# When the rings of gathered rows are filled, in a four-layer graph network on one core

### What does this kernel compute?

```python
# layer 0: three hops
for k in range(1, 4):
    z = segment_sum(edge_weight[:, None] * z[dst], src)
    y = y + z @ weights[k]
# layers 1 and 2: attention over incoming edges (src -> row, dst -> segment)
ex = exp(e - segment_max(e, dst)[dst]); a = ex / segment_sum(ex, dst)[dst]
agg = segment_sum(a[..., None] * values[src], dst)
# layer 3: the softmax runs over an edge's source, the sum over its destination
scores = einsum('ehd,ehd->eh', q[src], k[dest]) / sqrt(D)
weights = exp(scores - segment_max(scores, src)[src]) / segment_sum(exp(...), src)[src]
agg = segment_sum(v[src] * weights[..., None], dest)
```

### What was edited?

In the hops the wait on `summed` holds from the fourth group on (`n >= 3`) and no longer only from the seventeenth; its formula is the same. In layer 3 the wait on `scored` holds from the fifth group on. In layers 1 and 2 a group behind number `fill` (4 in layer 1, 7 in layer 2) waits, until the ring is full, for `scored` of `n - fill` groups; from there on the wait on `weighed` is as before.

```diff
@@ hop, GpSimd
             for n in range(GU):
                 s = n % RING
-                if n >= RING:
+                if n >= 3:
 
                     pool.wait_ge(summed, n - RING + 2 + NBLK // G + SLOTS)
                     pool.sem_inc(running, 1)
@@ softmax_pass
     hots = lag + 2
+    fill = 4 if loops is None else 7
     ring = lag + 1 if values_at is not None else RING if ringed else 4
@@ softmax_pass, GpSimd
             for n in range(GU if ringed else GROUPS):
                 s = n % ring
-                if n >= ring:
+                if n >= ring or ringed and n >= 4:
 
                     pool.wait_ge(weighed if at else scored, n - ring + 1 + (NBLK // G if ringed else 0))
                     pool.sem_inc(running, 1)
+                elif at and n > fill:
+
+                    pool.wait_ge(scored, n - fill)
+                    pool.sem_inc(running, 1)
                 for g in range(G):
```

### What does the profiler show before the change?

The page is one execution under the profiler, slowest core; times in us unless marked ns, Lnnn a source line. Parts: engine busy times, 40 slices in busy tenths (PEclk is TensorE's granted clock), DMA queues, the critical chain, the costliest instruction groups (busy, mean ns, idle before and its releaser), DMA issues. The chain is left out here.

```text
span 9746.6 us, 169378 instructions
## 1 busy us (share of the span) xinstructions
PE 6405.6 (66%) x37679; PEld 5585.7 (57%) x37680; DVE 6537.9 (67%) x22687; ACT 2118.4 (22%) x6216; POOL 6993.5 (72%) x7417
## 2 busy tenths in 40 slices
PE   7777655547776666639404677767776688876666
PEld 5666544436665566534204666556665588866665
DVE  7555566668777777736305888877777566667777
ACT  5222100001111111112101222232222222223333
POOL 7777777767777777777776777447775577757775
PEclk7555555556555567669756888889999655567777
DMA  0000011121112111134303333222222411123333
GB/s 25 2 2 2 18 53 53 53 61 53 52 53 59 53 53 53 53 76 148 98 2 89 104 104 104 83 50 56 55 55 51 102 54 53 53 69 108 108 108 98
DMA packets 436020, 614.60 MB, mean 63 GB/s; under 512 B 176561, under 2 KB 312069, under 8 KB 435109
## 3 DMA queue, kind: packets, MB, share of 16 engines
q0 software_dynamic: 257024, 486.93, 18.9%
q1 hardware_dynamic: 178305, 119.49, 4.3%
q10 hardware_dynamic: 292, 3.41, 0.1%
HBM read 520.17 MB, written 89.19 MB: 63 GB/s over the span
## 5 line engine op out<-in xcount | busy, mean ns | idle before, releaser
L1149 PE MATMUL hop_sums<-hop_rows,hop_weighted 128*128 x4992 | 1164.7, 407 | 1039.4 <-SPq L1285 692.2
L1098 POOL DMA_INDIRECT hop_rows<-hops,k_src_gather x1568 | 1483.6, 946 | 486.9 <-issue 467.6
L1149 PEld LDWEIGHTS hop_sums<-hop_rows,hop_weighted 128*128 128x128 f32 x4992 | 1000.6, 298 | 1146.2 <-issue 1145.6
L1470 POOL DMA_INDIRECT l_pass_rows<-left_table,k_dst_other x832 | 795.5, 956 | 430.4 <-issue 245.4
L1965 POOL DMA_INDIRECT l_weigh_rows<-row_table,l_weigh_ring x832 | 789.8, 949 | 309.9 <-issue 218.3
L1470 POOL DMA_INDIRECT l_pass_rows<-key_table,k_src_gather x784 | 744.9, 950 | 370.9 <-issue 233.9
L1470 POOL DMA_INDIRECT l_pass_rows<-related,k_dst_typed x832 | 788.7, 948 | 308.9 <-issue 241.8
L728 POOL DMA_INDIRECT src_sorted<-src_scatter_records,src_scatter_places x784 | 753.2, 961 | 260.5 <-issue 190.4
L1320 POOL DMA_INDIRECT dst_sorted<-rec,dst_places x768 | 753.9, 982 | 233.9 <-issue 233.9
L1098 POOL DMA_INDIRECT hop_rows<-in_x,k_src_gather x784 | 741.6, 946 | 248.1 <-issue 233.6
L1183 DVE TENSOR_SCALAR hop_weighted<-k_numbers,k_src_place,src_weight 128x128 f32<-128x128 f32 x2496 | 850.6, 403 | 13.6 <-issue 8.4
(11 more groups left out here) (468 smaller groups left out, 16953.6 us busy)
## 6 DMA issues: line engine op xcount, KB each, us to landing
related<-l_tables_rows SPq DMA_DIRECT2D x50, 1024.0 KB
hop_rows<-hops,k_src_gather POOLq DMA_INDIRECT x1568
l_pass_rows<-related,k_dst_typed POOLq DMA_INDIRECT x832
l_pass_rows<-left_table,k_dst_other POOLq DMA_INDIRECT x832
l_weigh_rows<-row_table,l_weigh_ring POOLq DMA_INDIRECT x832
src_sorted<-src_scatter_records,src_scatter_places POOLq DMA_INDIRECT x784, 2.1
hop_rows<-in_x,k_src_gather POOLq DMA_INDIRECT x784, 2.5
dst_sorted<-rec,dst_places POOLq DMA_INDIRECT x784
```

The source lines that it names most:

```text
L1098: nc.gpsimd.indirect_dma_start(rows[:, s * G + g, :], None, table_in, bass.IndirectOffsetOnAxis(ap=o.gather[:, c:c + 1], axis=0),).then_in ...
L1149: last = nc.tensor.matmul(sums[:, b, g, :], weighted[:, s % SLOTS, g, :], rows[:, bass.ds(slots[g], 1), :], start=True, stop=True)
L1470: nc.gpsimd.indirect_dma_start(rows[:, s, g, :], None, table, bass.IndirectOffsetOnAxis(ap=index[:, c:c + 1], axis=0),).then_inc(got[s], 16)
```

### How fast was the old version?

| | us |
|---|---|
| median of 3 runs | 9728.63 |
| profiled execution, its own time | 9748.33 |
| its span in the profile | 9746.6 |
| GpSimd (POOL) busy | 6993.5 (72%) |
| VectorE (DVE) busy | 6537.9 (67%) |
| TensorE (PE) busy | 6405.6 (66%) |
| DMA, mean over the span | 63 GB/s |

### Faster or slower?

Run time went up by 0.58%.

The changed kernel takes 9783.92 us (median of 8 runs, 9772.11 to 9788.36) against 9725.38 us before: a ratio of 1.0058, 95% interval 1.0047 to 1.0069, so 46 to 67 us longer and 58.5 us at the medians.

A forecast was written before the change was run, and what follows sets the result against it. The prediction took GpSimd's gather queue to bound the kernel where the change acts. Its terms, 16 + 12 + 3 (hops) + 20 (layer 3) + 1 (layers 1 and 2) = 52 us, took 9728.6 to 9781; it predicted 9780 us, range 9762 to 9796.

The forecast's parts named there:

- Hops, predicted 16 + 12 + 3 us: Hops 0, 1, 2: the fourth group waits until TensorE has summed the first, losing 16, 12 and 3 us.
- The gathers set the pace of the hops: Hops: GpSimd's gather queue is the bound, 1.25 us per gather with no gap, while TensorE waits for rows.
- No further loss behind the first wait: Hops, after the fourth group: a new group needs the third before it summed, already done by then; no further loss.
- Layer 3, predicted 28 us lost and 20 net: Layer 3's fifth group waits for first scores: 28 us lost, 10 absorbed, 18 net, plus some 2 for later waits.
- a gather which starts later moves the end of its stage: Gather stages: a later gather start delays the stage's end, unless the queue idled later anyway; layer 3 absorbs 10 us.
- Layers 1 and 2, predicted 0 to 3 us: Layers 1 and 2: the new limits are looser than the old steady ones, 0 to 3 us on both together.
- The sum: Whole kernel: 16 + 12 + 3 + 20 + 1 = 52 us added to 9728.6 us, giving 9781 us.
- The way to the other side: Bulk transfers at a pass's start and VectorE's setup run sooner, recovering the loss: about 9725 us; within 0.2% given 6%.

### Why was the prediction right, and where one of its terms was not?

The main cause of the measured 58.5 us is a lost head start of the gather queue: the traces place 33 us of it in the hops and 8 in layer 3. GpSimd issues gathers at 1.25 us each from the first to the last group of a hop. Formerly it went on while VectorE was still clearing its tiles, and had gathered six groups of hop 0 by the end of the first sums; now it stops at the fourth group until they are done. The changed kernel's trace has exactly one long wait in each hop, 16.8, 12.8 and 3.7 us beyond the usual gap, 33.3 together. None of it is made up: from hop 0's first gather to hop 2's last the changed kernel takes 3021.3 us, and a kernel without the limit in the hops, at the same pace of GpSimd, 2987.8. With the hops' part of the change alone the kernel took 37 us more (21 to 47).

*Hops, predicted 16 + 12 + 3 us.* Right. The prediction took the fourth group's turn from the first gather plus 15 us and the release from the end of the first sums; the waits came within 1 us of that. When the limit began at the ninth group the waits were 6.7, 4.6 and 0 us, against 6, 4 and 0 by the same reckoning, and clearing VectorE's two tiles twice in the changed kernel lengthened each wait by 13.2 us and the kernel by 33 us. The Trainium skill, page "Perfetto Trace Analysis", section "DMA Instruction — SWDGE (GPSIMD)", says that the profiler ends such an instruction when its descriptors are written and not when the data has moved; this trace agrees, with 0.94 us for a gather and a median of 2.5 us from issue to landing. So the queue's row shows its pace, and the wait must be reckoned to the consumer's end.

*The gathers set the pace of the hops.* Right, though the tile view that the prediction names for it does not show that TensorE waits for rows. In hop 0 of the changed kernel 131 waits of TensorE's sums, 314.6 us, end with SyncE's passing on of a landing, and 52, 123.0 us, with VectorE's additions; and the end of the hops moved by the queue's three waits.

*No further loss behind the first wait.* Right: at the other added waits of the hops the gap is 0.30 us, which stands there anyway.

*Layer 3, predicted 28 us lost and 20 net.* The direction was right; the term was two and a half times what the traces show. Two things were mis-sized. The wait before the fifth group was 19.0 us in the changed kernel and 25.8 with layer 3's part of the change alone, not 28: the first scores wait until SyncE, behind 32 small loads and two bulk transfers, passes on the first landing. VectorE's first product came 36.6 and 43.5 us after the first gather in these two, where the prediction reckoned with the 46.3 of the kernel before. And the step failed that a gather which starts later moves the end of its stage, less only the wait that stood there before. The gathers end 15 us later with the limit (1001.4 us on the average against 986.4), but the next stage starts 42 us behind VectorE's last product in every kernel, and not at a fixed distance from the last gather:

| kernel | limit in layer 3 | last gather - first | last product - last gather | next stage's first gather - last product | all |
|---|---|---|---|---|---|
| before | no | 989.3 | 15.1 | 42.4 | 1046.8 |
| hops' part alone | no | 981.4 | 23.0 | 42.2 | 1046.6 |
| layers 1 and 2 alone | no | 992.5 | 8.6 | 42.4 | 1043.5 |
| hops from the ninth group | no | 982.5 | 22.7 | 42.4 | 1047.6 |
| layer 3's part alone | yes | 1007.7 | 8.1 | 42.1 | 1057.9 |
| changed kernel | yes | 1000.5 | 11.7 | 42.2 | 1054.4 |
| changed, tiles cleared twice | yes | 996.0 | 11.7 | 42.2 | 1049.9 |

Without the limit the queue waited at the seventeenth group, by 6.6, 1.6, 10.8 and 3.9 us in the order of the table. The less it waited there, the further VectorE was behind it at the end, and the pass took nearly the same time: there, as these rows read, the end follows VectorE's work and only in part the queue; this was not tested apart. With the limit VectorE follows the queue by 8 to 12 us, and the queue's delay shows. The means of the last column are 1046.1 without the limit and 1054.1 with it: 8 us, not 20. Timed alone, layer 3's part cost 21 us (11 to 30), above what its pass shows. With the bulk transfers cut into pieces behind the landings, the same limit met a wait of 5.3 us beyond the gap and the pass took 1036.6 us. So it was the late passing on of landings by SyncE that made the wait long.

*Layers 1 and 2, predicted 0 to 3 us.* By the traces of layer 1 right (its gathers take 1063.8 us with and without the limit; layer 2's take 1052.3 with it and 1049.4 to 1054.8 without), by the timing not settled: alone this part measured 11 us (1 to 19).

*The sum.* 52 us were predicted and 58.5 (46 to 67) measured. The stretches that the traces show add up to about 33 + 8 = 41 us. The traced executions agree with that: the changed kernel's took 9772.67 us, and that of the kernel with the layers 1 and 2 part alone, at the same pace of GpSimd, 9731.74, which is 40.9 us less. The other 17.6 us lie in executions of which there is no trace, since the first of these is 11.3 us under the changed kernel's median and the second 6.4 above that of the kernel before. Whether they are the spread of executions, which is 8 to 28 us within one kernel, or a small cost of the change that the quicker executions lack, the runs do not tell. So the good sum is luck in part: the layer 3 term, 12 us too large, makes up for time whose place is unknown.

*The way to the other side* (with fewer gathers beside them, the transfers at a pass's start end so much sooner that the loss is made up) was small at most. SyncE spent 11.4 to 13.6 us on its last bulk load in three kernels with the limit and 14.4 to 16.6 us in four without it, 1 to 5 us less; in the hops nothing was made up.

### What carries over to other kernels?

Where one queue sets the pace of a stage, as GpSimd's gathers do in the hops here, a deep ring lets the queue run while its consumers set themselves up, and a limit on the lead costs the time from the limit's turn to the consumers' first result. Read it from two rows, the queue's first start and the consumer's first end. Then see by what the stage ends: where it ends by the consumers' work, as layer 3 did in part, the queue's delay is not all lost (15 us of later gathers cost 8 there). If a limit is wanted, it should begin no sooner than the first result, or the consumers' setup and the engine that passes landings on should be cleared of other work first.

### What did the runs show of the hardware?

GpSimd's pace for the same indirect DMA differed between executions by 0.3 to 0.4% (gathers 947 and 944 ns, scatters 962 and 958 ns at the median), so that its busy time differed by 17.7 us between the two profiled executions, whose spans differ by 24 us where the medians differ by 58.5. SyncE was held 11.4 to 16.6 us at the issue of one load in which every partition takes 50 pieces of 512 B (`l_keys`), and mostly 0.43 us at that of one fiftieth of it. The store of the same size just ahead of that load held it for 0.7 to 2.2 us only, so the load's size alone does not explain it; what does is not shown. The 32 small loads before them (`l_pass_brk`) took 22 to 32 us. All of this stood in SyncE's order before the first of 196 landings could be passed on.
